# Reading kept results back up to 17 units ahead in the last batch, with the forward stream's buffers as extra result slots

### What does this kernel compute?

```python
# layer 0, per channel: a long 2-D convolution with a generated kernel, plus a skip
y   = irfft2(rfft2(x) * rfft2(k))[..., :256, :256]      # k = outer product of two generated 256-tap filters
x1  = y + x * bias[:, None, None]
# layer 1: mixing of channels in the 2-D Haar domain
f1  = haar2d(x1)
acc = 0
for i in range(2):
    f4  = einsum('bchw,oc->bohw', f1 * v[i], conv_w[i])
    acc = acc + sign(f4) * relu(abs(f4) - tau[i])
out = haar2d(acc, inverse=True) + x1                    # x: 4 x 64 x 256 x 256, fp32
```

### What does the change do?

In the last batch (units from `LAST` = 192) the results have 21 slots instead of 7: the 7 of `done` and 14 buffers of the forward stream (6 of `img`, 2 each of `toep_x`, `toep_y`, `conv` and `rows`), each 256 KB. `result_slots` gives the slot of each unit and how often it was used before; `lead` grows from 4 to 17 steps over the last batch's first 26 units. The first read into such a buffer waits until the last coefficients are taken and the last layer-0 results are kept. A read-back waits for the store of 21 units before it in its slot, where it waited for that of 7 units before. Sizes, counts of transfers and the work of the compute engines stay as they are.

```diff
--- before.py
+++ after.py
@@ -17,7 +17,8 @@
 STEPS = 64 + 69 * BATCH + 8
 N_UNITS = BATCH * 2 * UNITS
 N_ITEMS = BATCH * 2 * ITEMS
-RING = 7
+RING, SPARE = 7, 14
+LAST = N_UNITS - 2 * UNITS
 B_SPEC, B_ROWS, B_CONV, B_COEF, B_MIX, B_COLS, B_DONE = 0, 1, 2, 3, 4, 6, 7
 
 
@@ -66,16 +67,32 @@
 
 
 def cols_bank(v):
-    return B_ROWS if v >= N_UNITS - 2 * UNITS and v % 2 else B_COLS
+    return B_ROWS if v >= LAST and v % 2 else B_COLS
 
 
 def done_bank(v):
-    return B_CONV if v >= N_UNITS - 2 * UNITS and v % 2 else B_DONE
+    return B_CONV if v >= LAST and v % 2 else B_DONE
 
 
 def users(bank, n):
 
     return n if n and bank(n - 1) == bank(n) else n - 1
+
+
+def result_slots():
+
+    uses, place = [0] * (RING + SPARE), {}
+    for v in range(N_UNITS):
+        n = (v - LAST) % (RING + SPARE)
+        slot = v % RING if v < LAST else (LAST + n) % RING if n < RING else n
+        place[v] = slot, uses[slot]
+        uses[slot] += 1
+    return place, uses
+
+
+def lead(v):
+
+    return 4 if v < LAST else 4 + min(SPARE - 1, (v - LAST) // 2)
 
 
 def schedule():
@@ -102,6 +119,7 @@
     ALU = mybir.AluOpType
     ACT = mybir.ActivationFunctionType
     fwd_at, inv_at, item_at = schedule()
+    result_place, result_uses = result_slots()
     img_nth, img_free_after = img_loads()
 
     ctx = ExitStack()
@@ -165,8 +183,8 @@
         x_loaded = [sem(f"x_loaded{s}") for s in range(2)]
         y_loaded = [sem(f"y_loaded{s}") for s in range(2)]
         kept = [sem(f"kept{s}") for s in range(2)]
-        resid_loaded = [sem(f"resid_loaded{s}") for s in range(RING)]
-        stored = [sem(f"stored{s}") for s in range(RING)]
+        resid_loaded = [sem(f"resid_loaded{s}") for s in range(RING + SPARE)]
+        stored = [sem(f"stored{s}") for s in range(RING + SPARE)]
         rows_psum = sem("rows_psum")
         rows_ready = sem("rows_ready")
         conv_psum = sem("conv_psum")
@@ -200,6 +218,14 @@
             if n > 0:
                 eng.wait_ge(s, n)
 
+        spare = ([img[:, k, :, :] for k in range(6)] + [tile[:, k, :, :] for tile in (toep_x, toep_y, conv) for k in range(2)] +
+                 [rows[:, k, :, :, :].rearrange("p c m i -> p c (m i)") for k in range(2)])
+        assert len(spare) == SPARE
+
+        def result(v):
+            slot = result_place[v][0]
+            return done[:, slot, :, :] if slot < RING else spare[slot - RING]
+
         block = ctx.enter_context(nc.Block())
 
         @block.sync
@@ -246,13 +272,18 @@
                 sp.dma_start(conv_dram[u], conv[:, u % 2, :, :]).then_inc(kept[u % 2], 16)
 
             def load_resid(v):
+                slot, uses = result_place[v]
                 sp.wait_ge(kept[v % 2], 16 * (v // 2 + 1))
-                after(sp, stored[v % RING], 16 * (v // RING))
-                sp.dma_start(done[:, v % RING, :, :], conv_dram[v]).then_inc(resid_loaded[v % RING], 16)
+                after(sp, stored[slot], 16 * uses)
+                if slot >= RING and uses == 0:
+                    sp.wait_ge(coef_ready, N_UNITS)
+                    for k in range(2):
+                        sp.wait_ge(kept[k], 8 * N_UNITS)
+                sp.dma_start(result(v), conv_dram[v]).then_inc(resid_loaded[slot], 16)
 
             def store(v):
                 after(sp, done_ready, v + 1)
-                sp.dma_start(out[v], done[:, v % RING, :, :]).then_inc(stored[v % RING], 16)
+                sp.dma_start(out[v], result(v)).then_inc(stored[result_place[v][0]], 16)
 
             for u in range(2):
                 load_x(u)
@@ -269,10 +300,11 @@
                     keep_conv(fwd_at[step])
                 if step - 2 in inv_at:
                     store(inv_at[step - 2])
-                if step + 4 in inv_at:
-                    load_resid(inv_at[step + 4])
-            for s in range(RING):
-                sp.wait_ge(stored[s], 16 * len(range(s, N_UNITS, RING)))
+                for v in [inv_at[step + k] for k in range(4, 4 + SPARE) if step + k in inv_at]:
+                    if inv_at.get(step + lead(v)) == v:
+                        load_resid(v)
+            for s in range(RING + SPARE):
+                sp.wait_ge(stored[s], 16 * result_uses[s])
 
         @block.tensor
         def _(pe):
@@ -512,9 +544,10 @@
 
             def take_done(v):
                 dve.wait_ge(done_psum, v + 1)
-                dve.wait_ge(resid_loaded[v % RING], 16 * (v // RING + 1))
-                result = done[:, v % RING, :, :].rearrange("p c w -> p (c w)")
-                V.tensor_tensor(result, ps[:, done_bank(v), :], result, ALU.add).then_inc(done_ready, 1)
+                slot, uses = result_place[v]
+                dve.wait_ge(resid_loaded[slot], 16 * (uses + 1))
+                V.tensor_tensor(result(v), ps[:, done_bank(v), :].rearrange("p (c w) -> p c w", c=2), result(v),
+                                ALU.add).then_inc(done_ready, 1)
 
             coarse = [coef[:, h, :, 0, :, 0] for h in range(2)]
```

### What does the profiler show before the change?

One profiled execution on the slowest core, in us unless ns is written; L12 is line 12 of the kernel. 1 busy time (PEld: TensorE's weight loads), 2 busy tenths in 40 slices (PEclk: granted clock), 3 DMA queues, 4 the chain that ended last, 5 costly groups with the idle time before them and its releaser, 6 DMA issues.

```text
span 1992.6 us, 41770 instructions
## 1 busy us (share of the span) xinstructions
PE 1882.3 (94%) x15888; PEld 1746.3 (88%) x15888; DVE 1234.4 (62%) x1586; ACT 1204.8 (60%) x1796; POOL 1212.0 (61%) x772
## 2 busy tenths in 40 slices
PE   5999998999999999999999999999999999977777
PEld 4999998999999999899999999899999999866655
DVE  3224556766656565866655555776665656778875
ACT  1335555766656666766655666666665656666654
POOL 0003555776645656866655656776664565699985
PEclk9999999999999999999999999999999999989989
DMA  6997775666797778576688887566678788422357
GB/s 197 280 272 225 212 212 155 185 212 214 219 282 234 250 234 239 156 217 217 214 272 243 244 238 247 159 212 214 221 233 272 238 246 236 150 80 96 103 171 235
DMA packets 288514, 425.18 MB, mean 213 GB/s; under 512 B 24896, under 2 KB 156352, under 8 KB 288320
## 3 DMA queue, kind: packets, MB, share of 16 engines
q1 hardware_dynamic: 288320, 422.51, 69.4%
HBM read 287.93 MB, written 134.48 MB: 212 GB/s over the span
## 4 chain that ended last, share of the span: by engine, by line
PE 83%; POOL 10%; DMA 3%; ACT 1%; DVE 1%; issue 1%; SPq 0%; ACTq 0%; DVEq 0%
PE ps L355 12%; PE ps L317 11%; PE ps L308 11%; PE ps L328 11%; PE ps L365 10%; PE ps L342 7%; PE ps L307 6%; PE ps L319 6%; PE ps L343 5%; PE ps L373 5%; POOL turned L568 4%; POOL mixed L555 4%; POOL coef L562 2%; DMA toep_y<-taps_dram 1%; DMA out<-done 1%
## 5 line engine op out<-in xcount | busy, mean ns | idle before, releaser
L555 POOL TENSOR_TENSOR mixed<-mixed,t_sb 128x1024 f32<-128x1024 f32 x256 | 496.4, 1939 | 332.2 <-ACT mixed L420 332.0
L568 POOL TENSOR_TENSOR turned<-coef,turned 128x512 fp32r<-128x512 f32 x256 | 400.5, 1565 | 435.8 <-ACT turned L429 435.8
L490 DVE SCALAR_TENSOR_TENSOR conv<-img,bias_sb,ps 128x256 f32<-128x256 f32 x512 | 223.4, 478 | 297.8 <-PE ps L319 288.0
L435 ACT CAST cols<-ps 128x512 fp32r<-128x512 f32 x256 | 150.2, 587 | 420.3 <-PE ps L365 419.7
L505 DVE SCALAR_TENSOR_TENSOR mixed<-mixed,signs 128x1024 f32<-128x1024 f32 x256 | 368.0, 1437 | 33.4 <-POOL mixed L555 33.1
L355 PE MATMUL ps<-mix,spec 64*128 64x128 f32 x4096 | 300.7, 286 | 54.4 <-DVE mixed L498 49.3
L308 PE MATMUL ps<-toep_x,img 128*128 128x128 f32 x2048 | 335.6, 276 | 8.5 <-DMA toep_x<-taps_dram 6.0
L355 PEld LDWEIGHTS ps<-mix,spec 64*128 64x128 f32 x4096 | 252.3, 189 | 89.4 <-issue 50.9
L562 POOL TENSOR_TENSOR coef<-mixed 128x512 f32<-128x512 f32 x256 | 328.6, 1284 | 1.3 <-DVE mixed L505 1.3
L517 DVE TENSOR_TENSOR done<-ps,done 128x512 f32<-128x512 f32 x256 | 176.1, 688 | 245.6 <-PE ps L373 240.2
L365 PE MATMUL ps<-inv,turned 128*128 128x256 f32 x2048 | 308.3, 293 | 15.1 <-POOL turned L568 14.9
(11 more groups left out here) (34 smaller groups left out, 2207.6 us busy)
## 6 DMA issues: line engine op xcount, KB each, us to landing
toep_y<-taps_dram SPq DMA_DIRECT2D x256, 256.0 KB, 4.6
conv_dram<-conv SPq DMA_DIRECT2D x256, 256.0 KB, 5.2
img<-in_x SPq DMA_DIRECT2D x128, 512.0 KB, 5.5
done<-conv_dram SPq DMA_DIRECT2D x256, 256.0 KB, 4.6
out<-done SPq DMA_DIRECT2D x256, 256.0 KB, 4.5
img<-in_x SPq DMA_DIRECT2D x128, 256.0 KB, 4.2
toep_x<-taps_dram SPq DMA_DIRECT2D x128, 256.0 KB, 3.9
toep_x<-taps_dram SPq DMA_DIRECT2D x128, 128.0 KB, 3.3
```

Source lines behind the costliest of these rows:

```text
L555: G.tensor_tensor(v, v, t_sb[:, h * ITEMS + q, :].unsqueeze(2).to_broadcast([P, 16, CH]), ALU.subtract).then_inc(diff_ready, 1)
L568: G.tensor_tensor(turned[:, v % 2, 1, :, :, :].rearrange("p c b (g r) -> p c (b g) r", r=2), coef[:, h, :, :, 2 * cp:2 * cp + 2, :].rearra ...
```

### How fast was the old version?

| | before |
|---|---|
| median of 3 runs | 1995.99 us (1995.82 to 1999.41) |
| profiled execution: own time / span | 1994.5 us / 1992.6 us |
| TensorE / GpSimd / VectorE / ScalarE busy | 94% / 61% / 62% / 60% |
| last five slices of 40, TensorE | 7 7 7 7 7 |
| last five slices, GpSimd | 9 9 9 8 5 |
| last five slices, DMA | 2 2 3 5 7 |

### Faster or slower?

The kernel needs nearly the same time, 0.27% less.

| | before | after |
|---|---|---|
| median of 10 executions | 1996.29 us | 1991.18 us (1989.18 to 1993.41) |
| ratio after / before | | 0.9973, 95% interval 0.9965 to 0.9981 |
| profiled execution: own time / span | 1994.5 / 1992.6 us | 1993.41 / 1991.6 us |
| start of the last column transform to the end of the span | 10.99 us | 6.73 us |

The kernel became 0.27% faster, 5.1 us by the medians. The profiled execution of after happens to be the longest of its ten, so the two spans differ by only 1.0 us; the stretches have to be compared one by one.

A forecast was written before the change was run, and what follows sets the result against it. It took GpSimd, then the chain of turning and column transform, to bound the last batch's inverse stream; 3.2 us of last-unit wait plus some 0.5 us of store landing made 3.7 us (0.19%), so 1992.3 us, range 1990.7 to 1994.6 us.

The forecast's parts named there:

- only the last units wait for a read-back: End of the last batch: the change saves only the last unit's wait, last addition ending near 1985.7 instead of 1988.92 us, 3.2 us.
- the last column transform was released by GpSimd and not by a transfer: Last unit: its column transform, 1981.61 to 1982.83 us, was released by GpSimd, so the saving counts from there.
- the last store would land sooner: Behind the last addition: with stores spread out, landing nearer 2.0 than 3.3 us, worth some 0.5 us more.
- the reads moved into the GpSimd-bound stretch might delay it: Opposing case: bunched read-backs cost 0.06 us for each of 64 units, 3.8 us, eating the gain; slower had 0.07.
- the last 17 read-backs: Last batch: issued a long way ahead, where slices with full GpSimd show DMA engines at 2 or 3 tenths.
- the time stays within 0.2%: Whole kernel's time against before: within 0.2% had chance 0.51, faster by over 0.2% 0.42, slower 0.07.

### Why was the prediction right, and which term was too small?

The main cause: SyncE issues all transfers in order and was held, in each unit of the last batch's end, by a wait for the store that it had issued one step earlier, in order to read back into that store's slot. It needed 2.34 us for a unit where the compute chain (turning, the two transforms and the addition) needed 1.91 us, fell behind over the last 20 units or so, and issued the last reads too late for the additions. The change made that store two steps old or older, and the read no longer holds SyncE. With the 7 slots of before and a read-back issued 3 steps ahead instead of 4, so that the store waited for is two steps old, the kernel took 1991.99 us beside 1995.69 us before; issued 5 steps ahead, so that it waits for the store just issued, it took 2040.42 us beside 1998.42 us. The changed kernel took 1991.18 us beside 1996.29 us and, in a second set of runs, 1992.15 us beside 1995.69 us.

The Trainium skill, page "DMA: Bandwidth & Descriptors", section "Anatomy of one DMA — SWDGE (gpsimd) path", states that DMA engines don't wait on semaphores themselves and that such a wait takes place on the issuing sequencer before dispatch. The trace agrees for SyncE's queue: before, a store whose sum was there went out only behind the held read, 0.37 us after it (1947.39 and 1947.76 us); its sum had ended at 1946.57 us.

Point by point:

- That only the last units wait for a read-back, and that the last column transform was released by GpSimd and not by a transfer: right. After the change the last addition follows the row transform at once, and the time from the last column transform's start to the last addition's end fell from 7.31 to 4.07 us. The prediction put this term at 3.2 us; it is 3.24 us.
- That the last store would land sooner, "worth some 0.5 us": the right direction, and the step that missed by size. From the last addition to the end it took 3.68 us before and 2.66 us after, so 1.0 us. The last store itself landed in 3.1 us before and in 2.0 us after, and the 0.5 us allowed for less than half of that. Before, the last stores went out in a heap (six between 1984.91 and 1989.3 us); after, one at a time, and stores landed in 2.1 us (median, 1930 to 1990 us) instead of 4.1 us. With this term the sum is 4.26 us, 0.21%, where the prediction had 3.7 us, 0.19%.
- That the reads moved into the GpSimd-bound stretch might delay it: they didn't. Between the same two GpSimd instructions lay 178.33 us before and 178.34 us after (178.51 us in a second profile), with twice the traffic from 1750 to 1800 us (62 and 121 GB/s). Where the prediction placed the last 17 read-backs, beside a full GpSimd and DMA engines at 2 or 3 tenths, it was wrong: they went out between 1920.7 and 1954.1 us, when GpSimd had begun its last addition of branches (1919.49 us), and from 1900 to 1950 us the DMA engines were busy to 6 tenths before and after. What moved into the GpSimd-bound stretch were reads of earlier units. The time didn't hang on this step.
- The forecast was 1992.3 us (1990.7 to 1994.6 us), and that the time stays within 0.2% was given the larger chance, 0.51 against 0.42 for faster. The first ten executions gave 0.27% (0.19 to 0.35%), the second set 0.18% (0.09 to 0.27%). The end stretch, 10.99 us before and 6.65 to 6.73 us in the changed kernel and in every variant that kept SyncE from holding up a late read, is the firmest measure, and 4.3 us lies inside both intervals. The undersized store term put the prediction on the other side of a bound that the effect nearly sits on, and on which side a set of runs falls is in part luck: the medians differ by 5.1 us in the first set and by 3.5 us in the second. What the medians of the first set show beyond 4.3 us, 0.8 us, is not traced to any stretch; the same kernel's stretch ahead of the last column transform was 65.38 us in one profile and 63.82 us in another.
- What the prediction left open is which part of the change matters. Moving the reads out of the end isn't needed: with 21 slots and the reads in their old place, 4 steps ahead, the kernel took 1990.78 us beside 1995.69 us, and the DMA engines carried 274 GB/s from 1930 to 1980 us where before they carried 233. Nor are the 14 further slots, as the 1991.99 us with 7 slots show. With the old wait for the store put back into the changed kernel, and the reads early, it took 1991.71 us beside 1995.69 us: the wait alone, without late reads and with stores that land in 2.0 us at the end, costs nothing that shows. No run held stores back without late reads, so that the 1.0 us behind the last addition comes from the heap of stores is argued from the times and not shown by a run of its own.

### What carries over to other kernels?

When one engine issues loads and stores in order, look at how old the store is that a load waits for, not only at how far ahead the load is issued: with a fixed ring, a longer lead makes that store younger and can make the kernel slower (42 us here for one step more). Compare the issue interval on the queue's own timeline with the interval of the compute chain; 2.34 against 1.91 us shows a queue that falls behind, where the busy shares hardly differ (of the 50 us from 1930 us on, TensorE was busy 44.2 us before and 43.8 us with the shorter lead). And where the read-ahead hides the lag until near the end, size such a gain by the last unit alone, its wait and the last landing: before, the first addition that waited for a read-back started at 1976.7 us, and the gain was some 4 us. With one step more lead the additions waited 25 times, and the loss was 42 us.

### What was not expected of the hardware?

More traffic didn't go with a later landing of a store. From 1930 to 1990 us the median was 2.5 us with 7 slots and 3 steps of lead, where the read was issued 0.43 us behind the store, and the traffic was 276 GB/s (1930 to 1980 us). It was 4.1 us before, where the store was issued 0.37 us behind a read, at 233 GB/s (1930 to 1980 us). With 7 slots and 5 steps of lead, again with the store right behind a read, it was 3.2 us, never under 3.1 us, at only 137 GB/s (both 1930 to 2030 us). That the read just ahead of it is what stretches a store's landing fits these runs; no run isolated it.
